# Expert blocks with every product on 128 rows, and a shared group moved from ahead of the expert blocks to behind them

## The diff under test

The unused 80 rows of the second part of the experts' down weights (`dH1`, `dL1`) and the unused 80 columns of `bh` are set to zero once, and the second transposition and the second down product of a block then work on all 128 rows. One shared group moves from ahead of the blocks to behind them (`PRE = 2`). The steps of the choice and of the table are taken in smaller pieces; the first eight scatters are spread between the splits of the expert weights. The gathers have a semaphore for each place in a group, and the second gather of a row block follows the first two by two. The normalisation of the first group of stage C and its transposition come behind the last shared tile, where they stood in the midst of the last group.

```diff
--- before.py
+++ after.py
@@ -47,7 +47,7 @@
 NBLK = 2 * B + E - 1
 XROW = D + E
 X_ROWS = E * CAP + (E - 1) * P
-PRE = 3
+PRE = 2
 NCHUNK = 10
 W1T = 4 * P + 2 * P + D + P
 W1X = 4 * P + D
@@ -339,7 +339,8 @@
             sem("bh_ready"))
         bh_turned, bhH_ready, bhL_ready, bdown_ready, y_made = (
             sem("bh_turned"), sem("bhH_ready"), sem("bhL_ready"), sem("bdown_ready"), sem("y_made"))
-        gathered = [sem("gathered0"), sem("gathered1")]
+        gathered = [[sem(f"gathered{r}_{i}") for i in range(BG)] for r in range(2)]
+        pads_zeroed = sem("pads_zeroed")
         kbd_zeroed, qT_turned, qT_ready = sem("kbd_zeroed"), sem("qT_turned"), sem("qT_ready")
         kbd_loaded = [sem("kbd_loaded0"), sem("kbd_loaded1")]
         va_loaded = [sem("va_loaded0"), sem("va_loaded1")]
@@ -381,6 +382,7 @@
         SPLIT_AT = (5, 10, 15)
         CH = 4
         LN_C = G + 2
+        LN_D = LN_C + G + 1
 
 
         @block.sync
@@ -607,6 +609,13 @@
             for g in range(G):
                 a_adds(g, g + 1 < G)
 
+            nc.gpsimd.memset(dH1.bitcast(F32), 0.0).then_inc(pads_zeroed, 1)
+            pool.wait_ge(wL_ready, SJ)
+            pool.wait_ge(z2_ready, 1 + NH0 * G)
+            pool.wait_ge(a_done, 1 + 2 * G)
+            nc.gpsimd.memset(dL1.bitcast(F32), 0.0).then_inc(pads_zeroed, 1)
+            for u in range(2):
+                nc.gpsimd.memset(bh[:, u, EF:], 0.0).then_inc(pads_zeroed, 1)
             pool.wait_ge(y_ready, 1 + NH0 * G)
             nc.gpsimd.memset(zeros, 0.0).then_inc(zeros_ready, 1)
             nc.gpsimd.iota(first_blk, [[1, NBLK]], base=0, channel_multiplier=0,
@@ -621,8 +630,8 @@
                 h, l, src = expert_chunk(c)
                 nc.gpsimd.tensor_tensor(l, src, h.bitcast(F32), ALU.subtract).then_inc(xsL_ready, 1)
 
-            def scatter(b):
-                for r in range(2):
+            def scatter(b, rs=(0, 1)):
+                for r in rs:
                     nc.gpsimd.indirect_dma_start(
                         out=x_d[:, :], out_offset=bass.IndirectOffsetOnAxis(ap=slots[:, b, r:r + 1], axis=0),
                         in_=row_of(b), in_offset=None).then_inc(rows_scattered, 16)
@@ -632,15 +641,15 @@
                 nc.gpsimd.indirect_dma_start(
                     out=X[:, b], out_offset=None, in_=y_d[:, :],
                     in_offset=bass.IndirectOffsetOnAxis(ap=y_slots[:, b, r:r + 1], axis=0),
-                    compute_op=ALU.add).then_inc(gathered[r], 16)
+                    compute_op=ALU.add).then_inc(gathered[r][b % BG], 16)
 
             experts_low(0)
             experts_low(1)
-            pool.wait_ge(slots_ready, 1)
-            for b in range(BG):
-                scatter(b)
             for c in range(2, NCHUNK):
                 experts_low(c)
+                if c == 2:
+                    pool.wait_ge(slots_ready, 1)
+                scatter((c - 2) // 2, (c % 2,))
             pool.wait_ge(slots_ready, 2)
             for b in range(BG, B):
                 scatter(b)
@@ -658,11 +667,12 @@
                 if g == PRE and PRE < G - 1:
                     zero_keys()
                 pool.wait_ge(b_done, 1 + 2 * (g + 1))
-                for b in range(g * BG, (g + 1) * BG):
-                    gather(b, 0)
-                pool.wait_ge(gathered[0], 16 * BG * (g + 1))
-                for b in range(g * BG, (g + 1) * BG):
-                    gather(b, 1)
+                for i in (0, 2):
+                    gather(g * BG + i, 0)
+                    gather(g * BG + i + 1, 0)
+                    for k in (i, i + 1):
+                        pool.wait_ge(gathered[0][k], 16 * (g + 1))
+                        gather(g * BG + k, 1)
 
             def split_low1(g, r):
                 n = 2 * g + r
@@ -731,8 +741,10 @@
 
             def c_norm_one(g, b):
 
-                if b == 0:
-                    act.wait_ge(ln_ready, LN_C + g + 1)
+                if g == 0 and b % 2 == 0:
+                    act.wait_ge(ln_ready, LN_C + b // 2 + 1)
+                elif g and b == 0:
+                    act.wait_ge(ln_ready, LN_C + g + 2)
                 t = bass.ds(g * BG + b, 1)
                 nc.scalar.activation(qn[:, b:b + 1, :], X[:, t, :], ACT.Identity, bias=cnb[:, t], scale=crs[:, t]
                                      ).then_inc(vN_ready, 1)
@@ -784,6 +796,8 @@
                 for i in range(c + 1):
                     before[i % 2] += 1 if i < 6 else 8 if i < 8 else EJ - 8
                 act.wait_ge(xs_loaded[c % 2], 16 * before[c % 2])
+                if c >= 8:
+                    act.wait_ge(pads_zeroed, 4)
                 h, l, src = expert_chunk(c)
                 nc.scalar.activation(h, src, ACT.Copy).then_inc(xsH_ready, 1)
 
@@ -810,10 +824,10 @@
                         b_high_x(g + 1)
                     b_high(n - 1)
                     b_side(n)
-                    if g == G - 1 and j == SJ - 1:
-                        for b in range(BG):
-                            c_norm_one(0, b)
                 b_high(SJ * g + SJ - 1)
+                if g == G - 1:
+                    for b in range(BG):
+                        c_norm_one(0, b)
 
             def blk_high_x(i):
                 act.wait_ge(bx_turned, i + 1)
@@ -894,7 +908,7 @@
             def d_norm_one(n, b):
 
                 if b == 0:
-                    act.wait_ge(ln_ready, LN_C + G + (1, 2, 2, 3)[n])
+                    act.wait_ge(ln_ready, LN_D + (1, 2, 2, 3)[n])
                     if n == 1:
                         act.wait_ge(x0_turned, BG)
                     elif n:
@@ -1396,6 +1410,11 @@
                 return norm_steps(hi - lo, lambda b: X[:, lo + b], cst[:, lo:hi], cmv[:, lo:hi], cvar[:, lo:hi],
                                   ctmp[:, lo:hi], crs[:, lo:hi], cnb[:, lo:hi], HD ** -0.5)
 
+            def rows_complete(g, lo=0, hi=BG):
+
+                for i in range(lo, hi):
+                    dve.wait_ge(gathered[1][i], 16 * (g + 1))
+
             def b_finish(g):
                 dve.wait_ge(down_done, 1 + SJ * (g + 1))
                 for i in range(BG):
@@ -1411,9 +1430,9 @@
                 if n in (6, 7, 8):
                     logits_copy(n - 5)
                 if n >= 9:
-                    route.take(17)
-                if n >= 11:
-                    table.take(9)
+                    route.take(7)
+                if n >= 12:
+                    table.take(7)
 
             def b_group(g, norm, route, table):
                 for j in range(1, SJ):
@@ -1421,11 +1440,12 @@
                     b_hidden(n)
                     if j == SJ - 1 and g + 1 < G:
                         b_low_x(g + 1)
+                    if n >= 9:
+                        route.take(5)
+                    if n >= 13:
+                        table.take(4)
                     b_low(n - 1)
                     b_side(n, norm, route, table)
-                    if g == G - 1 and j == SJ - 1:
-                        dve.wait_ge(gathered[1], 16 * BG)
-                        c_norm(0, BG).take_all()
                 b_low(SJ * g + SJ - 1)
 
             def blk_low_x(i):
@@ -1507,7 +1527,7 @@
             def c_steps(g, more):
                 norm = Steps()
                 if g + 2 < G:
-                    dve.wait_ge(gathered[1], 16 * BG * (g + 3))
+                    rows_complete(g + 2)
                     norm = c_norm(BG * (g + 2), BG * (g + 3))
                 if not more:
                     dve.wait_ge(qT_turned, BG * G)
@@ -1755,11 +1775,15 @@
                 b_group(g, norm, route, table)
                 if g + 1 < G:
                     b_hidden(SJ * (g + 1))
+                else:
+                    for i in (0, 2):
+                        rows_complete(0, i, i + 2)
+                        c_norm(i, i + 2).take_all()
                 b_finish(g)
             dve.wait_ge(b_done, 1 + 2 * G)
 
             nc.vector.memset(OT, 0.0).then_inc(ot_zeroed, 1)
-            dve.wait_ge(gathered[1], 16 * BG * 2)
+            rows_complete(1)
             norm = c_norm(BG, 2 * BG)
             norm.take(4)
             c_shift(0, 0)
@@ -1943,10 +1967,10 @@
 
                 if 6 <= n < 9:
                     b_logits(n - 5)
+
+            def b_side_late(n):
                 if n == 11:
                     b_totals()
-
-            def b_side_late(n):
                 if n == 4:
                     b_turn(1)
                 if 6 <= n < 8:
@@ -1959,13 +1983,6 @@
                     n = SJ * g + j
                     b_gate_up(n)
                     b_side(n)
-                    if g == G - 1 and j == SJ - 1:
-                        pe.wait_ge(vN_ready, BG * (2 * G + 1))
-                        for b in range(BG):
-                            for k in range(DT):
-                                mm = nc.tensor.transpose(bank[2][:, b * D + k * P:b * D + (k + 1) * P],
-                                                         qn[:, b, k * P:(k + 1) * P], ident[:])
```

(17 more changed lines are left out.)

## What the kernel has to compute

```python
# B=16 sequences, 128 tokens, width 256; every product in fp32
def moe_layer(h):                       # layer 0, feed-forward (the part that the change touches)
    probs = softmax(h @ Wr)                              # 8 experts
    weights, selected = top_k(probs, 2)
    C = einsum('tk,tke->te', weights, one_hot(selected, 8))
    expert_out = [silu(h @ Wg[e]) * (h @ Wu[e]) @ Wd[e] for e in range(8)]   # 176 hidden columns each
    moe = einsum('te,eth->th', C, expert_out)
    shared = silu(h @ Sg) * (h @ Su) @ Sd                # 704 hidden columns
    return moe + sigmoid(h @ Wsg) * shared

x = x + tanh(g_xattn[0]) * long_convolution(layernorm(x), filter, ctx)       # stage A
x = x + tanh(g_ffn[0])   * moe_layer(layernorm(x))                           # stage B
x = x + tanh(g_xattn[1]) * causal_attention(layernorm(x), ctx, ctx)          # stage C, 16 heads of 16
x = x + tanh(g_ffn[1])   * swiglu_with_8_lora_experts_top2(layernorm(x))     # stage D
```

## The kernel as it stood

| | before |
|---|---|
| median of three runs | 929.43 us (926.53 to 930.01) |
| the profiled execution | 936.89 us, span 935.2 us |
| TensorE matmul busy | 787.5 us (84%) |
| TensorE weight load busy | 610.4 us (65%) |
| VectorE / ScalarE / GpSimd busy | 569.5 / 309.0 / 252.6 us |
| mean granted TensorE clock | 0.878 |
| block matmuls of the down product (L2013) | 79.8 us, 451 ns each |
| block matmuls of gate and up (L1992) | 68.8 us, 450 ns each |

### One profiled run, no edit

The page is one execution under the profiler, slowest core; times in us unless marked ns, Lnnn a source line. Parts: engine busy times, 40 slices in busy tenths (PEclk is TensorE's granted clock), DMA queues, the critical chain, the costliest instruction groups (busy, mean ns, idle before and its releaser), DMA issues.

```text
span 935.2 us, 13155 instructions
## 1 busy us (share of the span) xinstructions
PE 787.5 (84%) x4214; PEld 610.4 (65%) x4214; DVE 569.5 (61%) x1206; ACT 309.0 (33%) x539; POOL 252.6 (27%) x252
## 2 busy tenths in 40 slices
PE   3887996848797999999995779898869899999995
PEld 2565775647686667666664546565547788788884
DVE  5888888432743333333324468888746876867854
ACT  2110010353422222222111356776723534334331
POOL 2979777362372000000007671101100000000000
PEclk9999999888897776776668769999869999999997
DMA  7110100231142121211106452121010101101000
GB/s 259 68 51 23 46 12 1 70 124 41 58 145 64 56 61 51 64 53 53 52 25 107 93 79 82 49 83 44 1 46 1 46 1 29 41 22 46 23 1 23
DMA packets 42923, 51.25 MB, mean 55 GB/s; under 512 B 7088, under 2 KB 36976, under 8 KB 42224
## 3 DMA queue, kind: packets, MB, share of 16 engines
q1 hardware_dynamic: 36720, 41.98, 14.4%
q0 software_dynamic: 6144, 8.52, 4.5%
HBM read 36.88 MB, written 13.59 MB: 54 GB/s over the span
## 4 chain that ended last, share of the span: by engine, by line
PE 45%; DVE 13%; POOL 8%; DMA 6%; issue 5%; ACT 4%; SPq 1%; DVEq 0%; ACTq 0%; POOLq 0%
PE bank L2141 20%; PE bank L2013 8%; PE bank L1992 6%; POOL x_d L626 4%; POOL X L632 3%; PE bank L1922 3%; DVE A L1485 3%; DMA A<-x_d 2%; DVE small L1475 2%; PE bank L2062 2%; DMA X<-y_d,A 2%; ACT A L873 1%; PE bank L1979 1%; PE bank L2048 1%; DMA A<-rows_d 1%
## 5 line engine op out<-in xcount | busy, mean ns | idle before, releaser
L2141 PE MATMUL bank<-R 128*128 128x512 f32 (+3 forms) x1080 | 221.4, 365 | 22.2 <-DVE R L1597 6.3
L2141 PEld LDWEIGHTS bank<-R 128*128 128x128 f32 (+1 forms) x1080 | 183.2, 193 | 57.6 <-issue 8.2
L632 POOL DMA_INDIRECT X<-y_d,A x32 | 49.7, 1553 | 222.0 <-DMA y_d<-A 202.0
L2013 PE MATMUL bank<-R 128*128 (+1 forms) x195 | 79.8, 451 | 1.2 <-DVE R L1445 1.0
L1922 PE MATMUL bank<-R 128*128 128x512 f32 x264 | 71.4, 425 | 5.3 <-DVE R L1375 4.3
L1992 PE MATMUL bank<-R 128*128 x234 | 68.8, 450 | 5.1 <-issue 5.0
L2013 PEld LDWEIGHTS bank<-R 128*128 128x128 f32 (+1 forms) x195 | 46.1, 236 | 32.9 <-issue 21.7
L1922 PEld LDWEIGHTS bank<-R 128*128 128x128 f32 x264 | 53.6, 209 | 17.2 <-issue 4.4
L1454 DVE TENSOR_SCALAR A<-bank,A 128x256 f32<-128x256 f32 x39 | 18.9, 483 | 70.8 <-PE bank L2013 70.8
L1830 PE MATMUL bank<-A 128*128 128x256 f32 x128 | 43.0, 418 | 22.2 <-issue 11.6
L584 POOL TENSOR_TENSOR A<-A 128x256 f32<-128x256 f32 x64 | 57.0, 890 | 13.1 <-DVE A L1138 12.9
(11 more groups left out here) (271 smaller groups left out, 1372.6 us busy)
## 6 DMA issues: line engine op xcount, KB each, us to landing
A<-x_d SPq DMA_DIRECT2D x39, 132.0 KB, 2.1
y_d<-A SPq DMA_DIRECT2D x39, 128.0 KB, 1.7
A<-rows_d SPq DMA_DIRECT2D x4, 1024.0 KB, 4.6
A<-in_w SPq DMA_DIRECT2D x8, 480.0 KB, 3.6
A<-in_w SPq DMA_DIRECT2D x5, 512.0 KB, 3.7
A<-in_ctx_one SPq DMA_DIRECT2D x8, 272.0 KB, 3.6
A<-in_ctx_half SPq DMA_DIRECT2D x8, 256.0 KB, 2.7
A<-in_ctx_nat SPq DMA_DIRECT2D x4, 512.0 KB, 3.7
```

The costliest lines, as they stand in the source:

```text
L632: nc.gpsimd.indirect_dma_start(out=X[:, b], out_offset=None, in_=y_d[:, :], in_offset=bass.IndirectOffsetOnAxis(ap=y_slots[:, b, r:r + 1], ...
L2013: mm = nc.tensor.matmul(DB[i % 2][:, 0:D], hX[0:rows, i % 2, a0:a0 + P], w[0:rows, bass.ds(at, D)], start=(m == 0), stop=(m == 5))
L2141: mm = nc.tensor.matmul(dst, a, m, start=start and n == 0, stop=stop and n == len(prods) - 1, skip_group_check=skip)
```

## Timing with the edit

Run time went down by 3.2%.

The changed kernel took 901.73 us (median of four runs, 898.26 to 903.25) against 929.72 us before (926.53 to 939.75) on the same chip: a ratio of 0.968, with a 95% interval of 0.960 to 0.975. The profiled execution of before was slower than its median and that of after a little faster than its own, so the two traces differ by 38.7 us (935.2 to 896.5 us) where the medians differ by 28 us.

What follows compares the result with a forecast made beforehand. TensorE was taken as the bound in the blocks, over 90% busy there. From 929.4 us, 45 us saved in the blocks and 8 us given back by the moved group made 892 us, range 876 to 912.

Steps and rivals of the forecast that it cites:

- the alternation makes each weight load wait: Down product of a block: loads alternating 128 and 48 rows each wait 0.22 us; six take 3.06 us, 1.5 with 128 throughout.
- The rival that it named: Gaps belong to weights picked by register, not row counts: blocks stay at 5.0 us, total about 937 us; slower had chance 0.04.
- this saves 45 us in the blocks: The 39 blocks go from 5.0 us each to 3.85 us, 150 us in all, 45 us less.
- both clock levels to stay mixed as before: In the blocks, about 4.0 us each at the slow level and near 3.5 at the fast; mixed, 3.85 us.
- the load of a block then holds the period near 3.5 us: Blocks at the fast level: VectorE 0.5 us, issue 1.1 and transfer 2.1 hold the period near 3.5 us.
- the move gives 8 us back: Moving a shared group behind the blocks: blocks start 2 us later, stage C some 6 us later, 8 us lost.
- a group of 25 us less the 12.8 and 10 us of waits: Behind the blocks, the moved 25 us group fills the 12.8 us hole and about 10 us of stage C waits.
- The blocks were expected 2 us later: Start of the blocks: 2 us later, part of the 8 us that the moved group gives back.
- 27 was forecast: Ahead of the blocks: the choice ends no sooner, so TensorE idles some 27 us there.
- Stage C was expected 6 us later: Start of stage C against the end of the blocks: some 6 us later, part of the 8 us back.
- The 12.8 us hole in the last group: Wait for gathers in the last shared group behind the blocks: 12.8 us, to vanish as the moved group fills it.
- The sum: Whole kernel: 929.4 - 45 + 8 = 892 us, range 876 to 912; faster by over 0.5% at chance 0.93.

## Afterwards

### Why the prediction was right, and where its steps were off

**The main cause.** The kernel became 28 us faster (929.7 to 901.7 us, ratio 0.968, interval 0.960 to 0.975) because the down product of an expert block no longer alternates between 128 and 48 rows. With these wider products alone in the kernel before, it took 892.6 us (887.5 to 900.9), 40 us less than the 932.95 us of the kernel before on the same chip (ratio 0.961, 0.953 to 0.968). The other half of the change, the shared group moved behind the blocks with the pieces spread to suit, costs time: with the old products put back into the changed kernel it took 949.0 us, 2.0% more than before (1.3 to 2.8%), and the changed kernel with three groups ahead again took 890.3 us, 11.5 us less than the 901.7 with two.

**That the alternation makes each weight load wait.** The prediction read this from the gaps of 0.22 us between the loads of a block, and it held. The rival that it named, that the gaps belong to the weights picked by a register, is out: with the wider products the weights are still picked so, and the gaps are gone. The starts of the weight loads are 0.51 us apart before and 0.22 us after at 1.2 GHz, 0.32 and 0.11 us at 2.4 GHz; six products at 1.2 GHz take 1.42 us where 1.5 was forecast. The proof is a kernel in which the same six products, three still on 48 rows, were only put into the order 128, 128, 128, 48, 48, 48: 904.3 us against 932.95 us, with loads on 48 rows 0.12 us apart and 0.32 us at the switch. The Trainium skill, TensorEngine Tiling (Array Packing), section Key Properties, says that a change of tiling mode drains TensorE. If products on 48 rows count as a mode of their own, which no run here shows, a product waits at each change of row count; the traces agree with that, with 0.32 us from a load on 48 rows to one on 128 at 2.4 GHz where equal neighbours need 0.12 us. The Trainium skill, TensorE: Matmul & The Clock Gate, section LDWEIGHTS, says that a weight load costs by its columns and not by its rows; the trace of before agrees, with 0.28 us on 48 rows and 0.29 us on 128 at 1.2 GHz. So the pad makes the weight loads no longer.

**That this saves 45 us in the blocks.** The size was right: from the first to the last scaling of a block (its last step on VectorE) it was 186.8 us before and 138.9 us after, 48 us less. One step behind it was not. The forecast took both clock levels to stay mixed as before, with 4.0 us a block at 1.2 GHz and 3.5 us at 2.4 GHz. In fact the granted clock of the stretch rose from 0.71 to 0.94. At 2.4 GHz the kernel before took 7.95 us for two blocks and the changed kernel 7.05, 0.45 us less a block; over 38 steps at that level alone this would be 17 us (an estimate from these two figures). The rest of the 48 us, by this estimate some 31, is that TensorE no longer spends blocks of 5.6 us at 1.2 GHz: part of it is the shorter work there, part the level itself, and no run parts the two.

**That the load of a block then holds the period near 3.5 us.** The period and the wait were right: two blocks take 7.05 us, and TensorE waits 16.4 us in the stretch for the rows of a block to arrive. The working behind the period was incomplete. Its three terms, 0.5 us on VectorE, 1.1 to the issue and 2.1 for the transfer, add up to 3.7 us, not 3.5, and they are only half of the loop; the other 3.4 us are the work of TensorE, ScalarE and VectorE up to the next scaling, and a turn of 7.1 us serves two blocks. That a half of the loop is about as long as one block is luck. With loads one block earlier the waits inside the blocks fall to 0.4 us, a block takes 2.9 us, and the changed kernel 873.9 us instead of 901.7. The gain of the change was cut by this loop, which the shorter products laid bare.

**That the move gives 8 us back.** The sign was right, the terms were not. Even as forecast they do not add up: a group of 25 us less the 12.8 and 10 us of waits that it was to fill leaves 2 us, where 6 was taken, with no word on the other 4. The blocks were expected 2 us later; their first scaling came 1.4 us earlier than before (2.7 us earlier than with the wider products alone). TensorE idled 29.9 us ahead of them, where 27 was forecast and 3.0 us stood before. Stage C was expected 6 us later against the end of the blocks, with 10 us of waits at its start counted as gone; it began 17.8 us later (55.3 against 37.5 us), and only 4 us came back between its first and last product of queries and keys (138.6 to 134.6 us): in place of two waits of 4.0 and 6.1 us at the start of stage C came four of 0.6 to 2.0 us, 5.5 us together. The 12.8 us hole in the last group did vanish, as forecast, but 4.5 us of waits came at its end, since the normalisation for stage C had moved there. In all the trace of the change ends 10.7 us behind that of the wider products alone; the medians say 9 to 16 us, by the pair compared.

**The sum.** 892 us forecast against 901.7 us measured, inside the range of 876 to 912. Between the two traces the change is worth 38.7 us, as the forecast had it (37); the medians say 28 us, since the profiled execution of before took 936.9 us against a median of 929.7 and that of after 898.3 against 901.7. By medians the wider products were worth 40 us where 45 was forecast, and the move cost 9 to 16 us where 8 was: the move was the step sized too small. By traces the blocks gave 48 us, the move cost 12 (17.8 less 4.0 and 1.4), and 3 us less passed behind stage C. The 10 us between the two accounts lie in the scatter between executions and are not given a cause here.

### What to carry to other kernels

Look in the timeline at weight loads with an idle bracket after each one: where products of different row counts alternate, put those of one row count together or pad them to the same rows, as long as the pad is free. Moving work from ahead of a stage to behind it pays only when a wait behind is longer than the one it opens ahead: here the wait of TensorE ahead grew from 3.0 to 29.9 us, while behind the blocks a hole of 12.8 us closed, waits of 4.5 us opened, and stage C became 4 us shorter. When a stage becomes shorter, look next at how far ahead its loads are issued; here loading one block earlier, into buffers that were there already, was worth as much again as the whole change (27.8 us).

### What the runs showed of the hardware

- The granted clock rose when work was taken out: 0.71 with alternating products, TensorE counted as busy for 94% of the stretch; 0.94 to 0.95 with 128 rows and 79% busy. With alternating products the busy share holds the waits at the switches (at 2.4 GHz single products of 0.38 us start 0.31 us apart, so TensorE counts as busy right through), and it says little about work done.
- Products on 48 rows did not keep the clock low: with three of six on 48 rows and two switches around them it was 0.80 with waits for loads (9.5 us), and 0.96 once the loads came a block earlier. With 128 rows throughout, waits for loads were there as well (15.5 us) and the clock was 0.95. So in these traces neither thing alone went with a low clock, and both together did. Each figure is that of one execution, and the 0.80 that of the slowest of four; why the clock falls is left open.
- A gap at a switch of row count costs about 0.2 us at 2.4 GHz (0.32 against 0.12 us) and 0.29 us at 1.2 GHz (0.51 against 0.22 us).
